# Attention output stored to DRAM and fetched back in the projection's layout, in place of transposes

## What was changed

The `out` and `sT` jobs are taken out. ScalarE copies `ps_o` to one of two buffers, the sync engine stores that to DRAM, and for each quarter of the projection's input (128 channels by 512 queries) fetches the channels straight into `sT`, and the denominators with each repeated over the 16 channels of its head. VectorE inverts the whole 128x512 tile of denominators, GpSimd multiplies (VectorE for the last quarter of all), and `wo` reads `sT`. The loads of `q` are issued in other places, and in the last batch all four `wo` jobs come after the last step.

```diff
-ST_STEPS = 3, 5, 9, 11
-WO_STEPS = 4, 7, 10, 12
+WO_STEPS = 4, 6, 11, 12
...
+INVERT_STEPS = [24, 36, 47, 6]
+JOIN_STEPS = [28, 40, 1, 7]
...
+            def store_output(i, b):
+                u, c = divmod(i, 2)
+                sp.wait_ge(o_read, b * 8 + i + 1)
+                sp.dma_start(outputs[b % 2, u, :, c * CHUNK:(c + 1) * CHUNK], o_sb[:, i % 2]).then_inc(o_stored[i % 2], 16)
+
+            def fetch_outputs(k, b):
+                h, c = divmod(k, 2)
+                cols = slice(c * CHUNK, (c + 1) * CHUNK)
+                sp.wait_ge(o_stored[c], b * 64 + 32 * h + 32)
...
+                heads = outputs[b % 2, 2 * h:2 * h + 2, :, cols].rearrange("u (j d) n -> (u j) d n", d=VW)
+                sp.dma_start(sT[:, h, cols], heads[:, 0:DH]).then_inc(s_in[k % 2], 16)
+                sp.dma_start(denom_inv[:, k % 2], heads[:, DH:DH + 1].broadcast_to([8, DH, CHUNK])).then_inc(s_in[k % 2], 16)
...
-                elif kind == "out":
-                    pe.wait_ge(o_read, b * 8 + i + 1)
-                    for t in range(4):
-                        last = pe.transpose(bank_[:, t * P:(t + 1) * P], o_sb[:, t * P:(t + 1) * P], ident[:, :])
-                elif kind == "sT":
...
-                            last = pe.transpose(bank_[:, (2 * h + t) * P:(2 * h + t + 1) * P],
-                                                s_sb[:, 2 * i + t, h * P:(h + 1) * P], ident[:, :])
                 elif kind == "wo":
-                    wait_read(pe, "sT", i, b)
+                    pe.wait_ge(joined, b * 4 + 3 + i // 2)
...
-                elif kind == "out":
...
-                    dve.reciprocal(denom_inv[:, :, :], o[:, :, :, DH]).then_inc(denom, 1)
...
-                    dve.tensor_tensor(dst, o[:, :, :, 0:DH], denom_inv[:, :, :].unsqueeze(3).broadcast_to([P, 4, NKV, DH]),
-                                      ALU.mult).then_inc(free["out"], 1)
...
+            def invert(k, b):
+                dve.wait_ge(s_in[k % 2], b * 64 + 32 * (k // 2) + 32)
+                dve.reciprocal(denom_inv[:, k % 2], denom_inv[:, k % 2]).then_inc(inverted, 1)
...
+            def join(k, b):
+                h, c = divmod(k, 2)
+                cols = slice(c * CHUNK, (c + 1) * CHUNK)
+                pool.wait_ge(inverted, b * 4 + k + 1)
+                pool.tensor_tensor(sT[:, h, cols], sT[:, h, cols], denom_inv[:, k % 2], ALU.mult).then_inc(joined, 1)
```

More of the change, by code:

```diff
@@ L76 @@
 PV_SLOT = 1
-OUT_HEAD, JOB_HEAD, SIDE_HEAD = 2, 0, 2
+READ_HEAD, JOB_HEAD, SIDE_HEAD = 2, 0, 2
 LEADS = [14, 12, 12, 14]
@@ L84 @@
 STEP_ROOM = 384
-PE_ROOM = {"xT": 60, "kv": 180, "q": 180, "vT": 60, "out": 60, "sT": 60, "wo": 180}
-DVE_ROOM = {"kv": 160, "q": 160, "out": 160, "wo": 400}
+PE_ROOM = {"xT": 60, "kv": 180, "q": 180, "vT": 60, "wo": 180}
+DVE_ROOM = {"kv": 160, "q": 160, "wo": 400}
 MAX_STEP = 8
-OUT_STEPS = 2, 6
-ST_STEPS = 3, 5, 9, 11
-WO_STEPS = 4, 7, 10, 12
+WO_STEPS = 4, 6, 11, 12
 XT_STEPS = 13, 15, 16, 17
@@ L108 @@
 for _u in range(UNITS):
-    put(_u * UNIT_STEPS + OUT_STEPS[1], "out", 2 * _u)
-    if _u:
-        put(_u * UNIT_STEPS + OUT_STEPS[0], "out", 2 * _u - 1)
     put(_u * UNIT_STEPS + MAX_STEP, "max", (_u + 1) % UNITS, 1 if _u == UNITS - 1 else 0)
-put(OUT_STEPS[0], "out", 2 * UNITS - 1, -1)
-for _i, _s in enumerate(ST_STEPS):
-    put(_s, "sT", _i, -1)
 for _i, _s in enumerate(WO_STEPS):
@@ L126 @@
 RESULT_LAG = 6
-SUMSQ_STEP = 3
-RMS_STEP = 7
-SCALE_STEPS = [8, 9, 14, 16]
+SUMSQ_STEP = 1
+RMS_STEP = 5
+SCALE_STEPS = [9, 10, 14, 16]
+INVERT_STEPS = [24, 36, 47, 6]
+JOIN_STEPS = [28, 40, 1, 7]
 PART_STEPS = [22, 23, 24, 25, 27, 30]
@@ L133 @@
               ("q", 2), ("q", 3)]
-LAST_STEPS = 43, 44, 45, 46
-LAST_JOBS = ("sT", 0), ("wo", 0), ("sT", 1), ("wo", 1)
 W_LOADS = 6 * HALVES + 1
@@ L143 @@
 assert JOBS[LAST_MAX][0] == "max" and LAST_MAX + 2 < STEPS
-NJOB = {"xT": 4, "kv": 2, "q": 4, "vT": 1, "max": UNITS, "out": 2 * UNITS, "sT": 4, "wo": 4}
+NJOB = {"xT": 4, "kv": 2, "q": 4, "vT": 1, "max": UNITS, "wo": 4}
 def banks_at(n, first=False):
@@ L178, in jobs_of @@
                 found[n] = kind, i, b + of, of & 1
-        if last and n in LAST_STEPS:
-            assert n not in found
-            found[n] = *LAST_JOBS[LAST_STEPS.index(n)], b, 0
     return found
@@ L208, in attention_ffn @@
         rope_sb = sb("rope_sb", [P, SEQ])
-        w8_bf = sb("w8_bf", [P, HALVES, DM], BF16)
         w8T = sb("w8T", [P, HALVES, DM], BF16)
@@ L238, in attention_ffn @@
         prob = sb("prob", [P, 3, NKV, CHUNK])
+        w8_bf = prob[:, 1, 0].bitcast(BF16)[:, 0:HALVES * DM].rearrange("p (h n) -> p h n", h=HALVES)
         w8_sb = prob[:, 0].bitcast(I32).rearrange("p (h n) w -> p h (n w)", h=HALVES)
[L240 to L243, removed]
+        o_sb = sb("o_sb", [P, 2, CHUNK])
+        denom_inv = sb("denom_inv", [P, 2, CHUNK])
+        sT = sb("sT", [P, HALVES, SEQ])
         resid = sb("resid", [P, TILES, DM])
@@ L264, in attention_ffn @@
         z_shift = [sb(f"z_shift{p}", [P, TILES]) for p in range(2)]
-        z = [s_sb, resid] + [prob[:, p].rearrange("p j (t d) -> p (j t) d", d=DM) for p in range(2)]
+        z = [sT.rearrange("p h (a d) -> p (h a) d", d=DM), resid] + [prob[:, p].rearrange("p j (t d) -> p (j t) d", d=DM) for p in range(2)]
         ps_t = ctx.enter_context(nc.psum_tensor("ps_t", [P, RING, CHUNK], F32))
@@ L282, in attention_ffn @@
         scratch = nc.dram_tensor("scratch", [3, P, 3, SEQ], BF16).ap()
+        outputs = nc.dram_tensor("outputs", [2, UNITS, P, SEQ], F32).ap()
         w_in = sem("w_in")
@@ L317, in attention_ffn @@
         o_read = sem("o_read")
-        denom = sem("denom")
+        o_stored = [sem(f"o_stored{p}") for p in range(2)]
+        s_in = [sem(f"s_in{p}") for p in range(2)]
+        inverted = sem("inverted")
+        joined = sem("joined")
         stats_done = sem("stats_done")
@@ L412, in load_k, with load_q @@
                 load_stack(kst[par], 0, slice(0, NKV), K_ORDER, b, k_in)
-            def load_q(half, b):
-                for j, heads in enumerate((slice(0, NKV), slice(NKV, 8))):
-                    load_stack(qst[half], 1 + half, heads, Q_ORDER, b, q_in[2 * half + j])
+            def load_q(u, b):
+                half, j = divmod(u, 2)
+                load_stack(qst[half], 1 + half, slice(NKV * j, NKV * (j + 1)), Q_ORDER, b, q_in[u])
+            def store_output(i, b):
[6 more added lines that the diff above has]
+                sp.wait_ge(o_stored[c], b * 64 + 32 * h + 32)
+                if b:
+                    sp.wait_ge(full["wo"], b * 4 - 2 + 2 * c)
+                if b or k >= 2:
+                    sp.wait_ge(joined, b * 4 + k - 1)
+                heads = outputs[b % 2, 2 * h:2 * h + 2, :, cols].rearrange("u (j d) n -> (u j) d n", d=VW)
+                sp.dma_start(sT[:, h, cols], heads[:, 0:DH]).then_inc(s_in[k % 2], 16)
+                sp.dma_start(denom_inv[:, k % 2], heads[:, DH:DH + 1].broadcast_to([8, DH, CHUNK])).then_inc(s_in[k % 2], 16)
             def load_max(u, b):
@@ L446, in batch @@
                     wait_apart(sp, pv_done, b * STEPS)
-                load_q(1, b)
+                load_q(2, b)
+                if not first:
+                    store_output(7, b - 1)
+                    fetch_outputs(3, b - 1)
+                load_q(3, b)
+                if first:
+                    load_x(range(2, NB // 2), x_in)
+                store_output(0, b)
                 load_max(1, b)
                 if first:
-                    load_x(range(2, NB // 2), x_in)
+                    load_x(range(NB // 2, NB), x_in)
+                store_output(1, b)
+                store_output(2, b)
+                fetch_outputs(0, b)
                 load_max(2, b)
-                if first:
-                    load_x(range(NB // 2, NB), x_in)
                 if not last:
                     store_parts(0, b + 1)
+                store_output(3, b)
+                if not last:
                     load_k(b + 1, 1 - par)
@@ L460, in batch @@
                     load_q(0, b + 1)
+                store_output(4, b)
+                fetch_outputs(1, b)
                 load_max(3, b)
@@ L463, in batch @@
                     store_parts(2, b + 1)
+                    load_q(1, b + 1)
+                store_output(5, b)
+                store_output(6, b)
+                fetch_outputs(2, b)
+                if not last:
                     load_max(0, b + 1)
             every_batch(sp, batch)
+            store_output(7, NB - 1)
+            fetch_outputs(3, NB - 1)
             def store_half(g, half):
@@ L483, in _, with job @@
         def _(pe):
-            def job(kind, i, b, par, before, bank_=ps_j[:, :], tail=False):
+            def job(kind, i, b, par, before, bank_=ps_j[:, :]):
                 if kind == "vT":
@@ L518, in job @@
                                         max_parts[:, :, :].rearrange("p s n -> p (s n)"), ident_bf[:, :])
-                elif kind == "out":
-                    pe.wait_ge(o_read, b * 8 + i + 1)
```

(64 more changed lines are left out.)

## The computation

```python
    scores = jnp.einsum('brknd,bkmd->brknm', q5, k) / scale
    scores = jnp.where(causal, scores, jnp.float32(-jnp.inf))
    p = jax.nn.softmax(scores, axis=-1)
    s = jnp.einsum('brknm,bkmd->brknd', p, v)
    s = s.reshape(b, N_HEADS, n, D_HEAD).transpose(0, 2, 1, 3).reshape(b, n, d)
    return x + s @ w_o
```

## Baseline

| | |
|---|---|
| median of 3 runs | 1245.55 us |
| profiled execution: its own time, its span | 1249.05 us, 1246.9 us |
| busy, share of the span: PE, DVE, ACT, POOL | 92%, 81%, 73%, 34% |
| chain of work that ended last: PE, DVE, DMA, ACT | 73%, 5%, 4%, 3% |
| DMA traffic | 68.23 MB, mean 55 GB/s |
| granted TensorE clock, mean | 0.951 |

### Profiler output for the unedited kernel

The page is one execution under the profiler, slowest core; times in us unless marked ns, Lnnn a source line. Parts: engine busy times, 40 slices in busy tenths (PEclk is TensorE's granted clock), DMA queues, the critical chain, the costliest instruction groups (busy, mean ns, idle before and its releaser), DMA issues.

```text
span 1246.9 us, 23552 instructions
## 1 busy us (share of the span) xinstructions
PE 1146.2 (92%) x7461; PEld 498.5 (40%) x7461; DVE 1012.1 (81%) x3194; ACT 914.6 (73%) x2134; POOL 421.1 (34%) x631
## 2 busy tenths in 40 slices
PE   5499989999999999999999999999999999988664
PEld 2123433444344434543354434543454335334442
DVE  5588778888888888888888887888888888953898
ACT  4147767788777877687778777787768776876797
POOL 2013432235223521443223522352244321223586
PEclk9569999999999999999999999999999999999665
DMA  3732460305130343006120603033300611000123
GB/s 109 160 52 69 149 128 9 45 2 104 39 53 2 65 78 53 2 14 129 27 28 2 115 28 51 2 68 75 53 2 16 127 30 25 2 2 1 34 102 135
DMA packets 45818, 68.23 MB, mean 55 GB/s; under 512 B 10240, under 2 KB 27392, under 8 KB 45696
## 3 DMA queue, kind: packets, MB, share of 16 engines
q1 hardware_dynamic: 45696, 66.74, 26.1%
HBM read 41.81 MB, written 24.12 MB: 53 GB/s over the span
## 4 chain that ended last, share of the span: by engine, by line
PE 73%; POOL 6%; issue 6%; DVE 5%; DMA 4%; ACT 3%; SPq 2%; POOLq 0%; ACTq 0%; DVEq 0%
PE ps_o L585 21%; PE ps_t L567 19%; PE ps_m L553 18%; PE ps_j L536 4%; PE ps_j L508 3%; POOL qkv L1206 3%; PE ps_j L523 2%; ACT prob L754 2%; PE ps_j L503 2%; DMA scratch<-parts 2%; DMA qst<-max_rows 1%; DVE masked L937 1%; PE ps_j L530 1%; PE ps_j L497 1%; POOL z_rstd L1156 1%
## 5 line engine op out<-in xcount | busy, mean ns | idle before, releaser
L754 ACT ACTIVATE prob<-ps_t 128x512 f32<-128x512 f32 (+3 forms) x1536 | 686.9, 496 | 246.1 <-PE ps_t L567 242.0
L937 DVE CUSTOM_DVE_ANT_0 masked<-ps_m,causal 128x128 bf16<-128x128 f32 (+3 forms) x1024 | 446.9, 486 | 77.2 <-PE ps_m L553 70.3
L567 PE MATMUL ps_t<-qst,kst 99*128 99x512 bf16 (+3 forms) x1536 | 480.0, 330 | 8.4 <-DMA qst<-max_rows 6.5
L553 PE MATMUL ps_m<-kst,qst 96*128 96x512 bf16 (+3 forms) x1536 | 453.4, 336 | 23.8 <-DMA qst<-scratch 18.4
L941 DVE TENSOR_REDUCE maxes<-ps_m 128x1 f32<-128x512 f32 x512 | 331.6, 685 | 54.5 <-PE ps_m L553 49.6
L1171 POOL TENSOR_SCALAR_AFFINE_SELECT prob<-prob 128x512 f32<-128x512 f32 x256 | 163.1, 637 | 583.6 <-ACT prob L754 583.6
L585 PE MATMUL ps_o<-prob,vst 128*32 128x512 f32 (+3 forms) x3072 | 328.6, 500 | 4.0 <-ACT o_sb L763 2.7
L553 PEld LDWEIGHTS ps_m<-kst,qst 96*128 96x128 bf16 x1536 | 140.4, 98 | 285.2 <-DVE maxes L937 92.8
L567 PEld LDWEIGHTS ps_t<-qst,kst 99*128 99x128 bf16 x1536 | 147.8, 98 | 185.4 <-ACT prob L754 109.2
L585 PEld LDWEIGHTS ps_o<-prob,vst 128*32 128x32 f32 x3072 | 61.5, 108 | 130.9 <-issue 84.8
L937 DVE DVE_READ_ACCUMULATOR2_ANT maxes<- 128x1 f32 x1024 | 84.9, 83 | 0.0
(11 more groups left out here) (133 smaller groups left out, 891.4 us busy)
## 6 DMA issues: line engine op xcount, KB each, us to landing
qst<-scratch SPq DMA_DIRECT2D x192, 128.0 KB, 5.6
scratch<-parts SPq DMA_DIRECT2D x15, 768.0 KB, 5.8
rows<-in_L_attn_x_dram SPq DMA_DIRECT2D x8, 1024.0 KB, 8.5
kst<-scratch SPq DMA_DIRECT2D x48, 128.0 KB, 4.3
out_dram<-prob SPq DMA_DIRECT2D x8, 512.0 KB, 2.9
scratch<-parts SPq DMA_DIRECT2D x10, 384.0 KB, 4.0
out_dram<-s_sb SPq DMA_DIRECT2D x4, 512.0 KB, 2.9
out_dram<-resid SPq DMA_DIRECT2D x4, 512.0 KB, 2.9
```

The source lines that it names most:

```text
L553: last = pe.matmul(ps_m[:, g, n * length:(n + 1) * length], qst[u // 2][0:KROWS, NKV * (u % 2) + j, qt * P:(qt + 1) * P], kst[par][0:KROWS ...
L567: pe.matmul(ps_t[:, i % RING, q0:CHUNK], kst[par][:, head, kt * P:(kt + 1) * P], qst[u // 2][:, NKV * (u % 2) + head, c * CHUNK + q0:(c + ...
L754: act.activation(prob[:, n % 3, head, q0:CHUNK], ps_t[:, i % RING, q0:CHUNK], ACT.Exp, scale=DH ** -0.5).then_inc(exped, 1)
L937: last = dve.tensor_tensor_reduce(masked[:, i % 2, m * length:(m + 1) * length], view[:, m, :], causal[:, CHUNK - length:CHUNK], 1.0, NEG, ...
```

## Timing with the edit

The kernel now needs 7.6% more time.

| | before | after |
|---|---|---|
| median | 1245.74 us (4 runs) | 1339.59 us (4 runs, 1335.44 to 1346.29) |
| ratio to before, 95% interval | | 1.0758 (1.0707 to 1.081): slower |
| span of the profiled execution | 1246.9 us | 1333.7 us |
| granted TensorE clock, mean | 0.951 | 0.916 |

What follows compares the result with a forecast made beforehand. TensorE was taken to set the pace through the attention (busy 138.33 of 140 us). From 1245.55 us, less 50 for transposes, plus 40 for stalls, 10 at step 6 and 7 at the end: about 1252 us, range 1208 to 1282.

Steps and rivals of the forecast that it cites:

- A reciprocal costs about 6 ns an element: VectorE's inversion of a 128x512 denominator tile: some 6 ns an element, estimated at 3.2 us for 512.
- a margin of 7 us between terms of 50 and 57: Whole kernel: 50 us saved on transposes against losses of 40, 10 and 7 us; likeliest a small loss, slower 0.48.
- the way to a gain (a reciprocal at 1 ns an element): Wide reciprocal on VectorE takes 0.7 us, absorbed by the ring of banks, about 1203 us in all; faster 0.38.
- An inversion stalls TensorE by 1.3 us, 40 us in all, and by 10 us more where it meets other work: TensorE behind VectorE's bank reads: 1.3 us for each of 31 inversions, plus 1.2 us a batch at steps 6 to 7.
- The ring: TensorE runs three banks ahead; the fourth would start at about 2.6 us but waits 3.2 + 0.69 us.
- 1.3 + 1.2 us: Stall where step 6's inversion runs straight into step 7's `wo` work: 1.3 us as elsewhere, 1.2 us more each batch.
- The transposes give back 50 us: TensorE in the attention: 384 transposes at 150 ns, 57.6 us, counted as 50 for overlap, nearly all on the path.
- The tail costs 7 us: Kernel's end: last chunk's store, fetch, inversion and product before `wo`, instead of two transposes, about 7 us more.
- The DMA traffic and the products on GpSimd have room: The DRAM stores and fetches and GpSimd's multiplications were said to have room; no time was added for them.

## Looking back

### Why the direction was right and the size wrong

**Main cause.** The kernel became 93.9 us slower (1245.74 to 1339.59 us) because 31 reciprocals of 128x512, 3.35 us each, stand whole between VectorE's reads of the max banks. TensorE can be only three banks ahead, so 29 of the 31 stall it by 1.9 to 3.5 us, and in 24 stretches behind them its clock is at the lower level. With the inversions cut to 16 columns, and all stores, fetches and products kept, the kernel took 1218.97 us, 120.6 us less; the kernel before with nothing but the 31 reciprocals added took 1359.00 us, 113.0 us more than before.

**A reciprocal costs about 6 ns an element: right.** It was worked out from one of 16 elements (250 ns) as 3.2 us for 512; it measured 3.346 us, where a read of 512 takes 0.683 us. This gave the right sign, by a margin of 7 us between terms of 50 and 57, and the way to a gain (a reciprocal at 1 ns an element) fell with it.

**An inversion stalls TensorE by 1.3 us, 40 us in all, and by 10 us more where it meets other work: the step that failed.** Two things were missing from it.

The ring was taken as empty at the start of an inversion and the banks as evenly spaced, one every 0.84 us, so that the fourth would come only after about 2.6 us. In the trace one bank was still unread when the inversion of step 47 began (at 508.43 us), TensorE wrote the other two within 1 us (at 508.63 and 509.02) and then stood for 2.86 us. The first bank behind one inversion of each of the other quarters, at steps 6, 24 and 36, in the timeline of the kernel after (start, duration, engine, what; idle time before it in brackets):

```profile
537.24 0.27 PE L571 MATMUL ps_m<-kst,qst 96*128 96x128 bf16 x2 [2.15 <-DVE maxes L937]
...
594.78 0.39 PE L571 MATMUL ps_m<-kst,qst 96*128 96x512 bf16 x1 [2.65 <-DVE maxes L941]
...
628.96 0.39 PE L571 MATMUL ps_m<-kst,qst 96*128 96x512 bf16 x1 [2.61 <-DVE maxes L941]
```

So the stall was about twice the 1.3 us counted, except at step 6, where 1.3 + 1.2 us had been counted and 2.15 us measured (there are seven such places, so that extra was 8.4 us by its own terms, not 10). Over the steps TensorE waited 76.1 us for VectorE's reads, against 3.1 us with narrow inversions: 73 us, or 2.4 us for each of 31, where 50 us had been counted.

And a stall was priced as its own length. Behind the one shown, the granted clock was 0.50 for 5.53 us of full work, and 105.8 us of the steps ran at that level, against 6.8 us before. With matmuls of zeros put into the stalls the clock stayed at 1.00 and the kernel took 1297.22 us, 42.4 us less. So of the 120.6 us about 42 are the clock and 78 the stalls (about 1.5 of these in the tail, 117.4 against 115.9 us). The Trainium skill, page "TensorE: Matmul & The Clock Gate", Part 1, puts the time lost to the ramp of the clock, of which it speaks as a warm-up, below 1% of a typical kernel; here, with 24 falls in the steps, it is 42.4 of 1339.59 us, 3.2%.

**The transposes give back 50 us: too much.** With the narrow inversions the steps ended at 1105.63 instead of 1140.96 us, 35.3 us earlier, and TensorE's busy time fell by 38.7 us (1146.2 to 1107.5), not by the 57.6 us of the 384 transposes' own busy time. That fits an overlap with their neighbours of more than the 7.6 us that was taken off, though no run shows it by itself. In the steps TensorE was busy 40.3 us less (1022.90 to 982.57) and idle some 5 us more (22.1 to 27.4).

**The tail costs 7 us: nearly.** From the last mask to the end it took 11.5 us more after the change (117.4 against 105.9), 10.0 us more with the narrow inversions (115.9). The last chunk in the kernel after (ScalarE's copy, store, fetch, inversion, product, first `wo`; start, duration, engine, what):

```profile
1217.59 0.60 ACT L774 ACTIVATE o_sb<-ps_o 128x512 f32<-128x512 f32 x1 [1.33 <-PE ps_o L603]
1218.21 0.32 SPq L414 DMA_DIRECT2D outputs<-o_sb  x1
...
1222.15 0.59 SPq L426 DMA_DIRECT2D sT<-outputs  x1
...
1227.50 3.35 DVE L953 RECIPROCAL denom_inv<-denom_inv 128x512 f32<-128x512 f32 x1 [3.67 <-DMA denom_inv<-outputs]
1230.89 0.69 DVE L1037 TENSOR_TENSOR sT<-sT,denom_inv 128x512 f32<-128x512 f32 x1
...
1231.63 3.06 PEld L554 LDWEIGHTS ps_m<-w_o_sb,sT 128*128 128x128 f32 x8 [10.00 <-DVE sT L1037]
```

Store and fetch take 9.3 us of it (1218.21 to 1227.50), the inversion 3.35.

**The DMA traffic and the products on GpSimd have room: right.** With them in place and narrow inversions the kernel is 27 us faster than before (1218.97 against 1246.01). In the profiled executions it is 25.3 us (spans of 1246.9 and 1221.6): 35.3 us from the steps less 10.0 us in the tail.

**Adding up the change:** steps without transposes -35, tail +10, stalls and tail inversion +78, clock +42: +95 us, measured +93.9. Each measured term is a difference between two of these kernels, so the sum had to come near. The prediction had -50, +7, +50 and nothing for the clock.

**Is it the amount of work on VectorE?** No, as far as tried. With two inversions of each batch whole and two narrow the kernel took 1275.47 us; with those two in pieces of 64 columns over eight steps, 15.3 us more work on VectorE, 1222.03 us (the pieces also began two steps earlier, which was not tried by itself). In pieces over only two steps, all four gave 1285.55 us: cutting helps as far as the pieces find room where they stand.

### What to carry to other kernels

On an engine that empties a ring of buffers, price an added operation by its longest uninterrupted stretch against the banks still free when it starts, not by the idle share of the engine: VectorE was 19% idle here, and 104 us of reciprocals added to the kernel before cost 113 us. Moving a division from the compact form (16 elements a lane) to a form with denominators repeated makes it grow with the repetition (here from 16.0 us in 64 operations to 107.1 us in 32); it then needs to be cut and spread, or, which was not tried here, done before the repetition. And after any new stall of TensorE, look at the granted clock behind it as well as at the gap.

### What the runs showed of the hardware

A stall of TensorE of 2.86 us cost more than its length, since the clock then fell to half for 5.53 us of work (from 512.37 to 517.90 us in the trace of the kernel after), and useless matmuls in the gap made the whole kernel 42.4 us faster. Reciprocals on VectorE ran at 6.25 ns an element ((3346 - 246) ns over 496 columns, from the two forms in one run), about six times the 1.04 ns of its reads of a bank ((686 - 420) ns over 256 columns, before the change); the Trainium skill, page "VectorE: DVE Perf Modes", section "Walkthrough: the 8-slice pipeline in each mode", says that the reciprocal is an iterative divide with a repeat count of 8, and that fits these runs, where an element of it takes about six times as long as one of a simple operation.
